# Attention layer kernel: first K/V projection reordered, its tables and weights loaded in the first phase

## The diff under test

The rotary tables for K (`cos2`, `sin2`, 2 MB each) and the K and V weights of head pair 0 are allocated and loaded in phase A, between the loads of `wq` and those of the core's own rows; the weight loads and the `wq` loads go through the buffers `xst_f` that also hold those rows. `rq_sb` has 2 buffers in place of 4. The projection of pair 0 is written as a function of its own: K projection and V projection follow each other in two PSUM banks, and the squares and norms of K are taken inside the loop over tiles, after each fourth tile. Transfers also get separate dependency names per tile.

```diff
+    cos2_sb = sbt(esq, "cos2_sb", [128, S], BF16)
+    sin2_sb = sbt(esq, "sin2_sb", [128, S], BF16)
+    wkv_sb = [sbt(esq, "wkv_sb0", [128, 2 * NCC * 128], BF16), None]
...
-    wst = [sbt(esa, f"wst{i}", [128, D], F32) for i in range(2)]
-    rq_sb = [sbt(esa, f"rq_sb{i}", [128, 512], BF16) for i in range(4)]
+    rq_sb = [sbt(esa, f"rq_sb{i}", [128, 512], BF16) for i in range(2)]
...
     for cc in range(NCC):
         b = cc % 2
-        dma(sA, wst[b][:, :], wq_d[cc * 128:(cc + 1) * 128, :], "wq",
-            writes=[trk(f"wst{b}")])
+        dma(sA, xst_f[b][:, 0:D], wq_d[cc * 128:(cc + 1) * 128, :], "wq",
+            writes=[trk(f"xst_f{b}")])
...
+    dma(sA, cos2_sb[:, :], cos2_d, "tbl", writes=[trk("cos2")])
+    dma(sA, sin2_sb[:, :], sin2_d, "tbl", writes=[trk("sin2")])
+    for j, wd in enumerate((wk_d, wv_d)):
+        b = j % 2
+        dma(sA, xst_f[b][:, 0:1024].rearrange("p (c m) -> p c m", m=128),
+            wd[:, 0:128].rearrange("(c p) m -> p c m", p=128), "wq",
+            writes=[trk(f"xst_f{b}")])
+        sA.op("vector", lambda e, b=b, j=j: e.tensor_copy(
+            wkv_sb[0][:, j * NCC * 128:(j + 1) * NCC * 128],
+            xst_f[b][:, 0:1024]),
+            reads=[trk(f"xst_f{b}")], writes=[trk("wkv0")])
...
-                writes=[trk("xT_sp")], eng="gpsimd")
+                writes=[trk(f"xT_sp{kt}")], eng="gpsimd")
...
     sB.raw("sync", lambda e: e.nop(), waits=all_dma_waits(), inc=False)
-    dma(sB, cos2_sb[:, :], cos2_d, "tbl", writes=[trk("cos2")])
-    dma(sB, sin2_sb[:, :], sin2_d, "tbl", writes=[trk("sin2")])
...
-    emit_load_wkv(0)
-    for f in [f for kt in range(KT) for f in kv_kt_fillers(0, kt)]:
-        f()
-    for f in kv_finale_fillers(0):
-        f()
+    def kv0_prologue():
+        NG = 4
+        for f, tag in kv_finale_fillers(0, tagged=True):
+            if tag == "ms":
+                f()
+        for kt in range(KT):
...
+            dma(sB, xf_b[xb][:, :], xT_sp[...], "xft", ...)
+            sB.op("tensor", kproj, ...)       # 8 matmuls -> ps_b6
+            sB.op("tensor", vproj, ...)       # 8 matmuls -> ps_c[0]
+            sB.op("vector", ...)              # kpre <- ps_b6 + bk
+            sB.op("vector", ...)              # vpre <- ps_c[0] + bv
+            sB.op("tensor", ...)              # ps_b6 <- rt2, kpre
+            sB.op("tensor", vtr, ...)         # ps_b7 <- vpre transposed
+            sB.op("vector", ...)              # rk <- ps_b6
+            sB.op("vector", ropek, ...)       # kT2[0] tile
+            sB.op("gpsimd", ...)              # ksq[kt % 4] <- kT2 * kT2
+            sB.op("vector", vsplit, ...)      # v_aug <- ps_b7
+            if kt % NG == NG - 1 or kt == KT - 1:
+                sB.op("tensor", mmg, ...)     # ps_st[0] <- sel, ksq x4
+                sB.op("vector", ...)          # knp <- max of ps_st[0]
+        for f, tag in kv_finale_fillers(0, tagged=True):
+            if tag == "tail":
+                f()
+
+    kv0_prologue()
```

More of the change, by code:

```diff
@@ L307, in build_program @@
         b = cc % 2
-        dma(sA, wst[b][:, :], wq_d[cc * 128:(cc + 1) * 128, :], "wq",
-            writes=[trk(f"wst{b}")])
+        dma(sA, xst_f[b][:, 0:D], wq_d[cc * 128:(cc + 1) * 128, :], "wq",
+            writes=[trk(f"xst_f{b}")])
         sA.op("vector", lambda e, b=b, cc=cc: e.tensor_copy(
-            wq_sb[:, cc * D:(cc + 1) * D], wst[b][:, :]),
-            reads=[trk(f"wst{b}")], writes=[trk("wq_sb")])
+            wq_sb[:, cc * D:(cc + 1) * D], xst_f[b][:, 0:D]),
+            reads=[trk(f"xst_f{b}")], writes=[trk("wq_sb")])
+    dma(sA, cos2_sb[:, :], cos2_d, "tbl", writes=[trk("cos2")])
[9 more added lines that the diff above has]
+            reads=[trk(f"xst_f{b}")], writes=[trk("wkv0")])
     otiles = [(o, min(512, FPAD - o)) for o in range(0, FPAD, 512)]
@@ L348, in f_load @@
                 x_full_d[kt * 512:(kt + 1) * 512, :]
-                .rearrange("(s p) d -> p s d", p=128), "xo",
+                .rearrange("(s p) d -> p s d", p=128), f"xf{kt % 2}",
                 writes=[trk(f"xst_f{b}")])
@@ L416, in q_back @@
                 sA.op("vector", lambda e, pq=pq, pp=pp, qn=qn: e.tensor_copy(
-                    rq_sb[pp][:, 0:qn], psa_q[pq][:, 0:qn]),
-                    reads=[trk(f"psa_q{pq}")], writes=[trk(f"rq{pp}")])
+                    rq_sb[pp % 2][:, 0:qn], psa_q[pq][:, 0:qn]),
+                    reads=[trk(f"psa_q{pq}")], writes=[trk(f"rq{pp % 2}")])
                 def rope_q(e, pp=pp, hp=hp, qoff=qoff, qn=qn):
-                    e.tensor_tensor(t1_sb[:, 0:qn], rq_sb[pp][:, 0:qn],
+                    e.tensor_tensor(t1_sb[:, 0:qn], rq_sb[pp % 2][:, 0:qn],
                                     sinq_sb[:, qoff:qoff + qn], ALU.mult)
@@ L430, in q_back @@
                 sA.op("vector", rope_q,
-                      reads=[trk(f"rq{pp}"), trk(f"qpre{pp}"), T["c_cosq"],
+                      reads=[trk(f"rq{pp % 2}"), trk(f"qpre{pp}"), T["c_cosq"],
                              T["c_sinq"]],
@@ L496, in build_program @@
     esb = ExitStack()
-    cos2_sb = sbt(esb, "cos2_sb", [128, S], BF16)
-    sin2_sb = sbt(esb, "sin2_sb", [128, S], BF16)
     kT2 = [sbt(esb, f"kT2_{i}", [128, S], BF16) for i in range(2)]
+    wkv_sb[1] = sbt(esb, "wkv_sb1", [128, 2 * NCC * 128], BF16)
     v_aug = [sbt(esb, f"v_aug{i}", [128, KC * 130], BF16) for i in range(2)]
     xf_b = [sbt(esb, f"xf_b{i}", [128, NCC * 512], BF16) for i in range(2)]
-    wkv_sb = [sbt(esb, f"wkv_sb{i}", [128, 2 * NCC * 128], BF16) for i in range(2)]
     wkv_f = [sbt(esb, f"wkv_f{i}", [128, NCC * 128], F32) for i in range(2)]
@@ L545, in kv_kt_fillers @@
             xT_sp[:, kt * NCC * 512:(kt + 1) * NCC * 512], "xft",
-            reads=[trk("xT_sp")], writes=[trk(f"xf_b{xb}")]))
+            reads=[trk(f"xT_sp{kt}")], writes=[trk(f"xf_b{xb}")]))
         def kproj(e, buf=buf, xb=xb):
@@ L887, in emit_ctx_spill, with kproj, vproj, vtr @@
             reads=[trk("ctx_hp")], writes=[trk("ctx_sp")])
-    emit_load_wkv(0)
-    for f in [f for kt in range(KT) for f in kv_kt_fillers(0, kt)]:
-        f()
-    for f in kv_finale_fillers(0):
-        f()
+    def kv0_prologue():
[4 more added lines that the diff above has]
+        for kt in range(KT):
+            xb = kt % 2
+            pp = kt % 2
+            dma(sB, xf_b[xb][:, :],
+                xT_sp[:, kt * NCC * 512:(kt + 1) * NCC * 512], "xft",
+                reads=[trk(f"xT_sp{kt}")], writes=[trk(f"xf_b{xb}")])
+            def kproj(e, xb=xb):
+                r = None
+                for cc in range(NCC):
+                    r = e.matmul(ps_b6[:, :],
+                                 wkv_sb[0][:, cc * 128:(cc + 1) * 128],
+                                 xf_b[xb][:, cc * 512:(cc + 1) * 512],
+                                 start=(cc == 0), stop=(cc == NCC - 1))
+                return r
+            sB.op("tensor", kproj, reads=[trk("wkv0"), trk(f"xf_b{xb}")],
+                  writes=[trk("b6")])
+            def vproj(e, xb=xb):
+                r = None
+                for cc in range(NCC):
+                    r = e.matmul(ps_c[0][:, :],
+                                 wkv_sb[0][:, NCC * 128 + cc * 128:
+                                           NCC * 128 + (cc + 1) * 128],
+                                 xf_b[xb][:, cc * 512:(cc + 1) * 512],
+                                 start=(cc == 0), stop=(cc == NCC - 1))
+                return r
+            sB.op("tensor", vproj, reads=[trk("wkv0"), trk(f"xf_b{xb}")],
+                  writes=[trk("ctx0")])
+            sB.op("vector", lambda e, pp=pp: e.tensor_scalar(
+                kpre_sb[pp][:, :], ps_b6[:, :], bk_sb[:, 0:1], None, ALU.add),
+                reads=[trk("b6"), T["c_bk"]], writes=[trk(f"kpre{pp}")])
+            sB.op("vector", lambda e, pp=pp: e.tensor_scalar(
+                vpre_sb[pp][:, :], ps_c[0][:, :], bv_sb[:, 0:1], None,
+                ALU.add),
+                reads=[trk("ctx0"), T["c_bv"]], writes=[trk(f"vpre{pp}")])
+            sB.op("tensor", lambda e, pp=pp: e.matmul(
+                ps_b6[:, :], rt2_sb[:, :], kpre_sb[pp][:, :], start=True,
+                stop=True),
+                reads=[trk(f"kpre{pp}"), T["c_rt2"]], writes=[trk("b6")])
+            def vtr(e, pp=pp):
+                r = None
+                for s in range(4):
+                    r = e.matmul(ps_b7[:, s * 128:(s + 1) * 128],
+                                 vpre_sb[pp][:, s * 128:(s + 1) * 128],
+                                 ident_sb[:, :], start=True, stop=True,
+                                 is_transpose=True)
+                return r
+            sB.op("tensor", vtr, reads=[trk(f"vpre{pp}"), T["c_ident"]],
+                  writes=[trk("b7")])
+            sB.op("vector", lambda e, pp=pp: e.tensor_copy(
+                rk_sb[pp][:, :], ps_b6[:, :]),
+                reads=[trk("b6")], writes=[trk(f"rk{pp}")])
+            def ropek(e, pp=pp, kt=kt):
```

(48 more changed lines are left out.)

## What the kernel has to compute

```python
q = hidden @ Wq + bq; k = hidden @ Wk + bk; v = hidden @ Wv + bv     # (b, s, 16, 64)
q = q * cos_pos + rotate_half_interleaved(q) * sin_pos               # the same for k
probs = softmax(einsum('bhqd,bhkd->bhqk', q, k) / sqrt(64))
ctx = einsum('bhqk,bhkd->bhqd', probs, v)
x = layernorm(x + ctx)
xr = mu_r * x + (1 - mu_r) * x_prev;  xk = mu_k * x + (1 - mu_k) * x_prev
out = sigmoid(xr @ W_r.T) * (square(relu(xk @ W_k.T)) @ W_v.T)
x = layernorm(x + out)
```

## Where the time went without the edit

| what | us |
|---|---|
| time, median of 2 runs | 4422.21 (4419.66 to 4424.77) |
| the profiled execution's own time | 4435.56 |
| its span (slowest core, number 6) | 4434.0 |
| phase A, from the start to the last load wait | 0 to about 418 |
| start of phase B to the first K/V matmul | about 418 to 447.4 |
| 16 tiles of K/V of head pair 0 | 447.4 to 601.9 |
| squares and norms of K, in four rounds, before the first attention | 601.9 to about 627 |
| TensorE busy, granted clock, 500 to 550 us | 35.4 of 50, 0.66 |
| TensorE busy, granted clock, 650 to 700 us (attention) | 44.0 of 50, 1.00 |

### Profiler output for the unedited kernel

One profiled execution on the slowest core, in us unless ns is written; L12 is line 12 of the kernel. 1 busy time (PEld: TensorE's weight loads), 2 busy tenths in 40 slices (PEclk: granted clock), 3 DMA queues, 4 the chain that ended last, 5 costly groups with the idle time before them and its releaser, 6 DMA issues.

```text
span 4434.0 us, 53268 instructions; the slowest of 8 cores (4405.2 to 4434.0 us)
## 1 busy us (share of the span) xinstructions
PE 3125.0 (70%) x19254; PEld 1164.7 (26%) x19520; DVE 1067.4 (24%) x2489; ACT 2448.1 (55%) x2333; POOL 245.0 (6%) x260
## 2 busy tenths in 40 slices
PE   2553658887887888788878878887887787014465
PEld 1322212223222222222222222222223222002232
DVE  2221322212221222122122212221221000055553
ACT  1442017775776777577757757775776788001111
POOL 0111010010001000000100010010001000100000
PEclk8666669998998999899989989998998899557866
DMA  6543321102110111111021111101110000231100
GB/s 197 162 148 129 112 76 48 58 20 68 51 52 25 65 48 39 58 48 48 20 77 48 48 40 58 48 29 58 58 48 12 9 1 1 96 113 43 46 26 38
DMA packets 80351, 262.79 MB, mean 59 GB/s; under 512 B 6242, under 2 KB 40290, under 8 KB 61410
## 3 DMA queue, kind: packets, MB, share of 16 engines
q1 hardware_dynamic: 77282, 242.59, 16.0%
q0 software_dynamic: 2816, 16.78, 0.9%
HBM read 225.27 MB, written 34.08 MB: 58 GB/s over the span
## 4 chain that ended last, share of the span: by engine, by line
PE 42%; ACT 28%; DVE 7%; issue 7%; DMA 4%; POOL 1%; DVEq 1%; ACTq 0%; SPq 0%; POOLq 0%; another core or an unknown queue 0%
ACT pt_sb L762 27%; PE ps_c L748 12%; PE ps_b L550 6%; PE ps_b L589 5%; PE ps_stB L737 5%; PE ps_stA L737 4%; PE ps_d L1115 2%; PE ps_d L1141 2%; PE ps_b L653 1%; PE ps_c L848 1%; DMA xf_b<-xT_spill 1%; DVE ctxT_f L773 1%; PE ps_c L780 1%; PE ps_t L1036 1%; DMA outn<-wk2t 1%
## 5 line engine op out<-in xcount | busy, mean ns | idle before, releaser
L762 ACT ACTIVATE pt_sb<-ps_stA,mhat_sb 128x1024 bf16<-128x1024 f32 x1024 | 1138.2, 1112 | 425.7 <-PE ps_c L748 263.1
L762 ACT ACTIVATE pt_sb<-ps_stB,mhat_sb 128x1024 bf16<-128x1024 f32 x1024 | 1138.6, 1112 | 270.8 <-PE ps_c L748 246.4
L748 PE MATMUL ps_c<-pt_sb,v_aug 128*65 128x512 bf16 x3968 | 1240.8, 395 | 0.0
L737 PE MATMUL ps_stB<-qT,kT 64*64 64x512 bf16 x4096 | 428.5, 404 | 182.7 <-ACT pt_sb L762 174.9
L737 PE MATMUL ps_stA<-qT,kT 64*64 64x512 bf16 x4096 | 430.9, 406 | 144.9 <-ACT pt_sb L762 129.6
L748 PEld LDWEIGHTS ps_c<-pt_sb,v_aug 128*65 128x65 bf16 x3968 | 279.8, 110 | 456.7 <-issue 456.7
L550 PE MATMUL ps_b<-xf_b,wkv_sb 128*128 128x512 bf16 x910 | 258.6, 432 | 94.9 <-DMA xf_b<-xT_spill 86.9
L737 PEld LDWEIGHTS ps_stB<-qT,kT 64*64 64x64 bf16 x4096 | 136.1, 104 | 603.4 <-issue 597.6
L737 PEld LDWEIGHTS ps_stA<-qT,kT 64*64 64x64 bf16 x4096 | 136.0, 104 | 582.6 <-issue 575.6
L644 POOL TENSOR_TENSOR ksq<-kT 128x512 bf16<-128x512 bf16 x128 | 131.6, 1037 | 2581.1 <-DVE kT L580 2560.6
L589 PE MATMUL ps_b<-xf_b,wkv_sb 128*128 128x512 bf16 x909 | 249.2, 421 | 27.0 <-DVE rk L570 17.1
(11 more groups left out here) (120 smaller groups left out, 2067.5 us busy)
## 6 DMA issues: line engine op xcount, KB each, us to landing
xf_b<-xT_spill SPq DMA_DIRECT2D x128, 1024.0 KB, 4.6
xst_f<-x_full SPq DMA_DIRECT2D x16, 2048.0 KB, 10.2
xT_spill<-xfT_st POOLq DMA_DIRECT2D x16, 1024.0 KB, 4.5
ctx_spill<-ctx_hp SPq DMA_DIRECT2D x8, 1088.0 KB, 6.0
xo_c<-x_own SPq DMA_DIRECT2D x17, 512.0 KB, 4.4
ctxg<-ctx_spill SPq DMA_DIRECT2D x17, 512.0 KB, 3.9
xst_f<-x_own SPq DMA_DIRECT2D x4, 2048.0 KB, 11.4
out<-xo_c SPq DMA_DIRECT2D x16, 512.0 KB, 2.6
```

The lines of the kernel that those rows point to most:

```text
L737: r = e.matmul(ps_st[g].rearrange("p (b n) -> p b n", b=2) [half * 64:half * 64 + 64, h, 0:qn], kT2[buf][h * 64:h * 64 + 64, c * 128 + hal ...
L748: r = e.matmul(ps_c[h][0:65, 0:qn], v_aug[buf].rearrange("p (k x) -> p k x", k=KC) [:, cp, h * 65:h * 65 + 65], pt_sb[:, (cp % 4) * 1024 + ...
L762: sB.op("scalar", lambda e, g=g, c=c, qn=qn, hp=hp: e.activation(pt_sb[:, (c % 4) * 1024:(c % 4) * 1024 + 2 * qn] .rearrange("p (b n) -> p ...
```

## Expected

Where the change acts, the prediction saw nothing always busy, but a serial TensorE-VectorE chain per tile. Reordering 35 plus norms 5 gave 40 us, moved loads cancelling: 4380 us against 4422, range 4345 to 4405.

## On the chip

Change in run time: -1.7%.

| | before | after |
|---|---|---|
| ratio of times, 95% interval | 1 | 0.9825 (0.9793 to 0.9856) |
| the profiled execution's own time, us | 4435.56 | 4355.47 |
| its span by core, us | 4405.2 to 4434.0 | 4338.2 to 4353.9 |

0.9825 of 4422.21 us is 4345, a gain of 77 us (64 to 92) where 42 had been forecast. The times behind the ratio after the change lie at 4355.5 to 4358.4 us, so taken straight from 4422.21 the gain is 64 to 67 us; the ratio is larger because it compares with further executions of the kernel before, some of them slower than 4422. In the profiled executions the median over the cores of the span fell from 4417.9 to 4345.7 us, by 72. Executions that ran slower because one die or both were granted a lower TensorE clock are left out of the ratios.

A forecast was written before the change was run, and what follows sets the result against it.

The forecast's parts named there:

- the serial chain: First K/V projection: each tile of head pair 0 is one chain, TensorE and VectorE by turns, taking 10.18 us.
- the cancelling loads: Phase B's first matmul about 20 us sooner, but all of phase A about 20 us later, so no net gain.
- the norms: K's squares and norms, moved under the tile loop: 5 us gained of the 25 their four rounds took.
- the tile: Head pair 0: V projection overlaps K's read-out, leaving 8.0 us serial, 2.2 us less for each of 16 tiles, 35 us.
- a denser TensorE may be granted more: First projection stage, clock 0.66 to 0.73: fewer pauses could raise the granted clock, at most doubling the gain.
- The way in which it might have ended slower: Loads hold phase A up by 60 us, not 20, and tiles hardly shorten: about 4435 us; over 2% slower 0.02.

## Review

### Why the prediction was right, and what it left out

The main cause of the gain is that the K/V projection of head pair 0, which stands alone before the first attention, shrank. From its first matmul to the first exponential of attention it took 183.3 us before and 115.5 after on core 3, 67.8 us of the 73.5 by which the span of that core fell. It shrank for two reasons of about equal weight. TensorE's mean granted clock over its tiles rose from 0.70 to 0.90, and the V projection runs while VectorE reads K out.

- **The clock.** The kernel before with the TensorE pauses of that projection filled by useless matmuls, and nothing else changed, ran at a mean granted clock of 0.98 there. Its stretch fell from 183.3 to 148.6 us and its ratio was 0.9908 (0.9874 to 0.9941). So 34.7 us are the clock, with the order unchanged. At a granted clock of 0.50, which is the level of 1.2 GHz, the first 8 matmuls of 128x512 took 3.57 us; at 1.00, the level of 2.4 GHz, 8 took 1.89 us where TensorE had paused before them and 1.74 where it had not. A clock of 0.67 over 20 us is a mixture of the two levels, with 3.30 and 2.90 us in a typical tile. The Trainium skill, "TensorE: Matmul & The Clock Gate", section "Wait — 56ns, not 53.3ns?", gives 426.7 and 215.7 ns from one N=512 matmul to the next at the two levels. The trace agrees: weight loads follow each other every 0.43 us at the start of the old projection, at a granted clock of 0.50, and 8 matmuls that follow others take 1.74 us, 0.22 us each, at 1.00.
- **The order.** Two kernels at nearly the full clock differ by the order of K and V: the filled old order took 148.6 us, the new order with the norms still after the loop 120.4. That is 28.2 us. A tile takes 5.40 us in place of 7.41, and the end of the loop gives a little back: in the old order the squares of K begin while the last V projection still runs, in the new one only after both projections.
- **The norms inside the loop** are worth 3 to 5 us: put back behind the loop, the stretch was 120.4 against 115.5 us (119.3 against 116.1 on core 0). The three steps, clock, order and norms, add up to the 67.8 us of core 3 by construction, as each is the difference between two of four kernels.
- **A second reading of the split** needs no fixed order of the steps. From the first K/V matmul to the last tile's transposes on core 3, TensorE did the same matmuls in 156.1 us before and in 88.3 us in the new order with the norms after the loop. It was busy for 107.6 of them before and for 69.9 after, and idle for 48.5 and 18.4. So 37.6 us went with the shorter matmuls and 30.1 with the shorter pauses, close to 34.7 and 28.2.
- **The moved loads nearly cancel**, as forecast. With the loads moved and the old projection the ratio was 0.9995 (0.9969 to 1.0021). In the full change, phase A's first cast of own rows came 15 to 21 us later by core, because the load of those rows waits for a buffer that the weights hold, behind the tables: on core 1 it was issued at 53.2 us, after the cast of the K weights at 52.5, and at 32.6 before. The first K/V matmul of phase B came at 435.7 to 447.8 us by core, against 440.0 to 448.6 before. Most cores gain some microseconds (the median of the first exponential is 5.6 or 5.7 us sooner), the latest core between nothing and 4.
- **The rest of the kernel** didn't move: from the first exponential to the first weight load of phase C it is 3162.9 us before and 3161.9 after on core 3. (That is seven tenths of the kernel's time; the forecast called attention nine tenths of it, and nothing hangs on that.) Phase C took 628.7 and 625.2. So of this core's 73.5 us of span, 69.1 had come by the first exponential.

The forecast of 4380 us, 42 us faster, with a range of 4345 to 4405, had the sign and the mechanism right: the serial chain, the cancelling loads and the norms. The size was almost out of it: 4345 lies on the lower bound, and its interval, 4331 to 4358 us, reaches beyond. The step that failed in size was the tile. It was summed as 3.30 + 2.90 us of projections, 0.76 and 0.70 of read-outs and 0.3 of hand-overs, 8.0 us. The read-outs held (0.77 and 0.70), and so did the hand-overs (0.30); the two projections took 1.89 + 1.74 = 3.63 us and not 6.20, so the tile took 5.40. They had been copied from a stretch at clock 0.66 to 0.73 into a chain with shorter pauses. The forecast did name this ("a denser TensorE may be granted more", at most a doubling) and left it out of the sum.

A smaller error went the other way. The 8.0 us were taken from one typical tile of 10.18 us, where the average was 9.83, so 16 tiles would have given 30 us and not 35. At the durations of the full clock the same sum gives 5.4 us a tile, 4.4 less than that average, 71 us in all. The measured 67.8 us are less, although the norms bring 3 to 5 more, because the clock is low in the first tile and after each norm round within the loop.

The way in which it might have ended slower, phase A held up by 60 us and tiles bound by loads of 8.91 us, didn't come: the hold-up was 15 to 23 us by core, and after the first tile TensorE never waited for a load in this projection.

What stays open is the new order at the low clock: it could not be held there without adding pauses to it, and that wasn't tried.

### What to carry to other kernels

Before summing durations of matmuls from a stretch, read its granted clock and ask whether the change removes the pauses that keep it low; if it does, give the sum at both levels, since here the clock was worth as much as the reordering itself. Take the durations from an average over the stretch and not from one tile. A cheap test for the clock is to fill the pauses with matmuls whose result nobody reads: when the stretch gets shorter with more work, the clock was the cost. Moving the loads to an earlier phase gained next to nothing here, where that phase also begins by waiting for loads; look there for the wait before counting the one that is removed.

### What the runs showed of the hardware

- Pauses of about 1 us were enough to keep the clock down for most of the time. The old projection paused three times in each 10.18 us tile, for 0.99 to 1.05 us each, and its mean granted clock was 0.70 over 156 us. It did not lie still: on core 6 it was 0.66 from 500 to 550 us, 1.00 from 562.3 to 569.7 and 0.57 from 570 to 578, with three pauses of about 1 us a tile all the while. With the pauses filled the mean was 0.98, and in the new order with the norms after the loop it was 0.97, where TensorE still paused twice in each tile, for 0.79 and 0.40 us, and was idle 4.45 of 20 us.
- One longer wait was enough as well. In each norm round of the loop TensorE was idle for 3.10 us before the 4 norm matmuls, on all cores, and each time the next K projection began at the low clock, also where the norm matmuls themselves still ran at the full one (1.02 us for the 4 in 12 of the 32 rounds, 1.86 in the others). In the round shown, the K projection took 3.53 us in place of 1.89, so 1.6 us of clock come on top of the wait. The mean granted clock is 0.90 with the norms in the loop and 0.97 without them.
- Adding 192 matmuls of 128x512 to the kernel before made it 0.9% faster (ratio 0.9908), and cost nothing that could be read in a tile: 7.41 us with them and 7.42 without, both at a granted clock of 1.00.
